# Reordering the passage from attention to the experts, and 39 expert tiles in place of 40

## The edit

SyncE no longer waits for the scatter of the batch before ahead of the last repack. It waits for the last batch's scatter ahead of the pads instead. On ScalarE the high halves of parts 2 and 3 move behind the last batch's own work. On VectorE the low half of part 0 moves from ahead of the chain to the gap behind the scales, and the low half of part 2 goes to GpSimd, behind the scatter. On GpSimd the inverse square root moves ahead of the low half of part 1. The number of expert tiles goes from 40 to 39, with the loop and the waits fitted to a number that isn't a multiple of four.

```diff
--- before.py
+++ after.py
@@ -41,7 +41,7 @@
 CAP = TOK + P
 DUMMY = E * CAP
 ROW = D + 4
-TILES = 40
+TILES = 39
 NOTOK = 1 << 20
 MASKED = -1e30
 
@@ -697,7 +697,6 @@
                 iterate(sp, body)
 
                 sp.wait_ge(pv_done, 4 * B * QUADS)
-                sp.wait_ge(row_out, 16 * NB * (B - 1))
                 repack(B * QUADS - 1, QUADS - 1)
                 collect(B - 1)
                 spread(B - 1)
@@ -706,6 +705,7 @@
                         sp.wait_ge(w1_lo[w - 2], 1)
                     load_w1(sp, c, w1, w, w1_in)
 
+                sp.wait_ge(row_out, 16 * NB * B)
                 sp.wait_ge(pad_ready, 1)
                 for e in range(E):
                     behind = sp.value_load(padi[0:1, e:e + 1], min_val=0, max_val=DUMMY - P)
@@ -774,9 +774,10 @@
 
                 iterate(pool, body)
                 divide(B - 1)
+                rstd(B - 1)
                 low_w1(pool, c, 1, w1_hi).then_inc(w1_lo[1], 1)
-                rstd(B - 1)
                 scatter(B - 1)
+                low_w1(pool, c, 2, w1_hi)
                 pool.wait_ge(row_out, 16 * NB * B)
 
             @block.vector
@@ -982,10 +983,8 @@
 
                 parts = tail(B - 1, B - 1, END, "end")
                 for k, f in enumerate(parts):
-                    if k == 0:
+                    if k == 11:
                         low_w1(dve, c, 0, w1_hi).then_inc(w1_lo[0], 1)
-                    if k == 11:
-                        low_w1(dve, c, 2, w1_hi)
                     f()
                     if k == len(parts) - 3:
                         pad_rows()
@@ -1053,15 +1052,15 @@
                 act.wait_ge(pv_done, 4 * B * QUADS)
                 act.wait_ge(pk_in[1], PK * (2 * B - 1))
                 act.activation(raw[1][:], psO[:], ACT.Copy).then_inc(o_out, 1)
-                for w in range(3):
+                for w in range(2):
                     high_w1(act, c, w, w1_in, w1_hi)
                 for half in range(2):
                     normal(B - 1, half)
-                for j in (4, 5):
+                for j in (4, 5, 6):
                     tail_copy(B - 1, B - 1, END, "end", j)
-                high_w1(act, c, 3, w1_in, w1_hi)
-                tail_copy(B - 1, B - 1, END, "end", 6)
                 gates(B - 1)
+                for w in range(2, 4):
+                    high_w1(act, c, w, w1_in, w1_hi)
 
             @block.tensor
             def _(pe):
@@ -1359,16 +1358,16 @@
 
             for r in range(U):
                 body(0, r)
-            with eng.Fori(1, TILES // U - 1) as i:
+            with eng.Fori(1, TILES // U) as i:
                 for r in range(U):
                     body(i, r)
-            for r in range(U):
-                body(TILES // U - 1, r)
+            for t in range(TILES - U + 1, TILES):
+                body(t // U, t % U)
 
         def ahead(i, r, k):
 
             i, r = (i + 1, r + k - U) if r + k >= U else (i, r + k)
-            return None if isinstance(i, int) and i >= TILES // U else (i, r)
+            return None if isinstance(i, int) and U * i + r >= TILES else (i, r)
 
         def expert_of(eng, t):
             return eng.value_load(c["tile_e"][0:1, bass.ds(t, 1)], min_val=0, max_val=E - 1)
@@ -1404,7 +1403,7 @@
 
                 tiles(pool, body)
                 for r in range(U):
-                    pool.wait_ge(stored[r], 16 * (TILES // U))
+                    pool.wait_ge(stored[r], 16 * ((TILES + U - 1 - r) // U))
 
             @block.scalar
             def _(act):
@@ -1490,7 +1489,7 @@
                 norm(0, 1)
                 low(0, 0)
                 tiles(dve, body)
-                result(TILES // U - 1, U - 1)
+                result((TILES - 1) // U, (TILES - 1) % U)
 
             @block.tensor
             def _(pe):
@@ -1544,7 +1543,7 @@
                 rows_T(0, 0)
                 tiles(pe, body)
                 final = pe.value_load(c["tile_w"][0:1, TILES - 1:TILES], min_val=0, max_val=(E - 1) * WIDE)
-                model(final, TILES // U - 1, U - 1)
+                model(final, (TILES - 1) // U, (TILES - 1) % U)
 
 
 def build(nc, x, ctx_1024, g_xattn, g_ffn, wq, wkv, wout, bout, w_red, wg, w1, b1, w2, b2, out):
```

## The program it belongs to

```python
x = x + tanh(g_xattn) * xattn(layernorm(x), ctx)      # 8 x 512 tokens, 256 wide, 16 heads, causal over 512 + 512 keys
# the feed-forward layer, on h = layernorm(x), all 4096 tokens
logits = (h @ w_red) @ normalised(wg).T               # 16 wide, then 8 experts
gates = softmax(logits); idx = argmax(gates); score = gates[idx]
y = gelu(h @ w1[idx] + b1[idx]) @ w2[idx] + b2[idx]   # w1: 256 x 1024, w2: 1024 x 256, one pair for each expert
x = x + tanh(g_ffn) * y * score
```

## Baseline

| | us |
|---|---|
| time, median of 3 runs (lowest, highest) | 1264.35 (1259.81, 1264.52) |
| the profiled execution's own time | 1264.11 |
| its span in the profile | 1262.4 |
| TensorE matmul busy | 1125.2 (89%) |
| VectorE busy | 831.9 (66%) |
| ScalarE busy | 711.6 (56%) |
| GpSimd busy | 345.4 (27%) |
| ScalarE's last copy out of the value sums (line 1055) ends at | 938.4 |
| GpSimd's split of part 1 (line 477) | 977.0 to 984.9 |
| last of the slots (line 904) made at | 1002.8 |
| first transposition of an expert tile (line 1500) | 1020.4 |
| last matmul of the experts ends at | 1254.4 |

### One profiled run, no edit

The page is one execution under the profiler, slowest core; times in us unless marked ns, Lnnn a source line. Parts: engine busy times, 40 slices in busy tenths (PEclk is TensorE's granted clock), DMA queues, the critical chain, the costliest instruction groups (busy, mean ns, idle before and its releaser), DMA issues. The chain is left out here.

```text
span 1262.4 us, 28537 instructions
## 1 busy us (share of the span) xinstructions
PE 1125.2 (89%) x8626; PEld 622.9 (49%) x8627; DVE 831.9 (66%) x1405; ACT 711.6 (56%) x1585; POOL 345.4 (27%) x361
## 2 busy tenths in 40 slices
PE   4998999999999999999999999999961349999997
PEld 2655554333443444444443443433311149999996
DVE  5743348777778778878778777778501626676665
ACT  2554453676676676676667667666742324444443
POOL 5643240221322323223223223133231402111111
PEclk9998997999999999999999999999975569999999
DMA  4599955665664754845745756663014456666662
GB/s 138 217 311 273 344 212 145 114 97 118 122 110 99 130 95 104 143 76 113 135 77 125 121 91 123 110 107 86 25 41 161 161 199 223 235 231 224 238 236 99
DMA packets 96228, 189.67 MB, mean 150 GB/s; under 512 B 18029, under 2 KB 58799, under 8 KB 89904
## 3 DMA queue, kind: packets, MB, share of 16 engines
q1 hardware_dynamic: 92720, 180.56, 56.0%
q0 software_dynamic: 3456, 8.46, 2.4%
HBM read 95.95 MB, written 46.88 MB: 113 GB/s over the span
## 5 line engine op out<-in xcount | busy, mean ns | idle before, releaser
L122 DVE TENSOR_REDUCE nm<-psA 128x1 f32<-128x640 f32 x500 | 502.8, 1021 | 147.5 <-PE psA L117 140.5
L1032 ACT ACTIVATE wide<-psS 128x512 f32<-128x512 f32 (+1 forms) x896 | 445.7, 575 | 190.1 <-PE psS L1087 188.1
L1087 PE MATMUL psS<-W 104*128 104x512 bf16 (+3 forms) x1024 | 288.8, 346 | 15.5 <-ACT wide L1032 14.0
L1099 PE MATMUL psO<-wide,W 128*32 128x512 f32 (+3 forms) x2048 | 226.8, 526 | 1.7 <-POOL wide L746 1.6
L115 PE MATMUL psA<-W 96*128 96x512 bf16 x500 | 193.6, 387 | 7.1 <-ACT wide L1032 3.3
L746 POOL TENSOR_SCALAR_AFFINE_SELECT wide<-wide 128x512 f32<-128x512 f32 x128 | 78.3, 635 | 438.8 <-ACT wide L1032 438.8
L1087 PEld LDWEIGHTS psS<-W 104*128 104x128 bf16 x1024 | 79.6, 97 | 229.4 <-ACT wide L1032 188.1
L1422 ACT ACTIVATE g<-fH,b1T 128x128 f32<-128x128 f32 x320 | 91.4, 368 | 118.8 <-PE fH L1511 115.8
L116 PE MATMUL psA<-W 96*128 96x128 bf16 x500 | 150.9, 302 | 0.0
L1511 PE MATMUL fH<-hh,wide 128*128 128x128 bf16 x1920 | 121.8, 221 | 5.6 <-DVE hh L1448 5.6
L1511 PEld LDWEIGHTS fH<-hh,wide 128*128 128x128 bf16 x1920 | 115.1, 99 | 7.8 <-issue 6.1
(11 more groups left out here) (176 smaller groups left out, 1222.0 us busy)
## 6 DMA issues: line engine op xcount, KB each, us to landing
wide<-W SPq DMA_DIRECT2D x40, 1024.0 KB
W<-qk_parts SPq DMA_DIRECT2D x192, 128.0 KB, 5.1
qk_parts<-part SPq DMA_DIRECT2D x16, 1152.0 KB, 6.3
v_quads<-vs SPq DMA_DIRECT2D x8, 2048.0 KB, 9.6
W<-v_quads SPq DMA_DIRECT2D x32, 512.0 KB, 7.1
W<-qk_parts SPq DMA_DIRECT2D x192, 64.0 KB, 4.6
stage<-in_L_ffn_w_dram SPq DMA_DIRECT2D x16, 512.0 KB, 4.0
wide<-in_L_ffn_w_dram SPq DMA_DIRECT2D x4, 2048.0 KB, 7.9
```

Of the source, the lines that this page charges most:

```text
L122: return dve.tensor_reduce(c[f"nm{q % 2}"][:, i, h:h + 1], ps[:, 0:TM + (i + 1) * P], AX.X, ALU.max, negate=True)
L1032: act.activation(pr[g % 2][:, h, 512 * k:512 * k + width(bank)], psS[cols_r.bank(kind, "exp", q, u, k)][:, 0:width(bank)], ACT.Exp).then_i ...
L1087: ins = pe.matmul(ps[:, at:at + nq], ks[q][0:SROWS + MROWS, h, kb * P:(kb + 1) * P], qs[q][0:SROWS + MROWS, h, q0:T], start=True, stop=True)
L1099: ins = pe.matmul(psO[32 * h:32 * h + 32, q0:T], vq[q][:, kb, h, :], pr[g % 2][:, h, at:at + T - q0], start=kb == 0, stop=kb == KB - 1)
```

## A guess before measuring

The prediction took a serial chain from last attention batch to first expert tile as the bound, with TensorE nearly idle, then TensorE for every expert tile. 1264.35 - 10 (passage) - 5.5 (tile) gave 1248.8, forecast 1249 us, range 1244 to 1256.

## Measured

Faster: a run takes 1.6% less time than it did.

The changed kernel takes 1242.37 us (1241.79 to 1243.51) beside 1264.42 us (1259.81 to 1264.52) for the kernel before: a ratio of 0.9835, interval 0.9812 to 0.9859. It is 22 us faster. The forecast of 1249 us had the direction right and about 70% of the size, and its range began at 1244.

What follows compares the result with a forecast made beforehand.

Steps and rivals of the forecast that it cites:

- The repack starts when its data is there: Head of the last batch's chain: last repack starts at the scalar copy's end, 938.4 us, not 943.59; gains 5.0 us.
- The splits leave the chain, ScalarE's second high half then paces it: Additions to row normalisation: additions no longer behind VectorE's 4.43 us split; ScalarE free at 971.9 against 988.82 us, 16.9 ahead.
- From the slots to the end of the passage: After routing: pads follow the scatter, ending near 1003.5 us against about 1014 before; net gain of the passage 10 us.
- Routing takes as long as it did: Between normalised rows and slots: routing time unchanged, so slots come near 986 instead of 1002.8 us.
- The last splits exclude each other, and end with the pads: Passage end: GpSimd's split until about 999.4 us, then VectorE's 4.41 us, ending near 1003.8; pads near 1003.5.
- One tile less: Expert stretch, bound by TensorE: one tile of 74 matmuls goes, 5.6 us by rate, 5.5 us in the sum.
- The strongest way to the other side: GpSimd's two 7.9 us splits, excluding VectorE's, delay routing, weight loads and last split by 22 us or more: about 1271 us.

## Looking back

### Why the prediction had the direction right and the size too small

The kernel went from 1264.42 to 1242.37 us, 22 us, where 15.5 us were forecast. The passage, from the start of ScalarE's last attention copy to the first transposition of an expert tile, went from 82.58 to 68.48 us. The main cause of the measured gain is that the last batch's chain no longer stands behind work that isn't its own. ScalarE begins to normalise the last rows 17.2 us earlier after its last attention copy (33.84 against 51.03 us). Two removals make that up. With only the wait for the earlier scatter put back ahead of the repack, the rows come 4.8 us later. With only the two low-half splits put back ahead of the additions and of the inverse square root, they come 12.1 us later, and the time rises to 1256 us. Together that is 16.9 of the 17.2 us. Behind the rows 3.1 us of it are lost again on the way to the experts, which leaves 14.1. The expert tile that was left out gives another 5.0 us.

Step by step:

- **The repack starts when its data is there: forecast 5.0 us.** Right. It started 5.1 us earlier behind the last copy, and the edit that put the wait back cost 4.8 us at the normalised rows.
- **The splits leave the chain, ScalarE's second high half then paces it: forecast 16.9 us in all.** Right. It was 17.2 us. ScalarE went from the high half (966.60 + 3.62 us) straight to the rows at 970.12 us. The scales were ready at 967.4 us, 3 us ahead of the forecast's 970.6, and that gained nothing, since ScalarE was still busy.
- **From the slots to the end of the passage: forecast to give back 6.6 us (16.8 at the slots, 10.2 at the end).** This is the step that failed. It gave back 4.1 us: 18.2 us ahead at the slots, 14.1 at the first transposition. The forecast ended the old passage at about 1014 us, with the landing of the scatter. The landing was indeed at 1013.9 us, but GpSimd waited for it, and GpSimd's own leaving takes 2.68 us from that point. All engines passed on at 1016.9 us, and the first row load came 3.84 us behind the landing. In the changed kernel GpSimd's leaving starts at the end of its split (996.8 us) and is over at 999.5 us, before the pads land (1001.04 us), so it costs nothing there: the first row load came 1.15 us behind the landing. With GpSimd made the last engine again, the first row load came 3.9 us behind the landing, 2.7 us more. The prediction had no term for this, and it is 2.7 of the 4.1 us by which it undersized the passage (14.1 in place of 10); with it the forecast's 6.6 us given back would have been 3.9. The other 1.4 us stood at the slots already (18.2 in place of 16.8).
- **Routing takes as long as it did.** Nearly. In the first profiled execution the slots came another 1.0 us sooner, because TensorE's granted clock was 1.00 during the logits matmuls (1.05 us in place of 1.87 at the clock of 0.50). In a second measurement's profile the clock stayed at 0.50 there, and that gain was gone. It belongs to the run.
- **The last splits exclude each other, and end with the pads.** Right. VectorE's split was held until GpSimd's ended at 996.76 us, and it ended itself at 1001.06 us, beside the pads at 1001.04. The Trainium skill, "SBUF — State Buffer", section Who interferes with whom, calls the pair of ports that VectorE and GpSimd share an exclusive lock, for which a VectorE instruction with two SBUF inputs contends with a GpSimd instruction that reads SBUF. The split is such an instruction on both engines. The trace agrees: 10.01 us for a split that takes 4.42 us alone, of which 5.7 us passed before GpSimd's was over.
- **One tile less: forecast 5.5 us.** Slightly too much (its own rows, 74 of 1326 matmuls in 100 us, gave 5.6): 5.0 us in the traces, from the first expert transposition to the last matmul. With 40 tiles in the changed kernel that stretch was 234.43 us, with 39 it was 228.5 to 229.3 us.
- **What was left in the medians.** Of the 6.6 us between forecast and measured gain, 4.1 are the passage and -0.5 the tile. 1.5 us lie ahead of the passage, where nothing was changed; eight traces with the same attention code reach the start of the passage anywhere from 933.15 to 937.79 us, and why is open. 1.5 us more are the medians against the profiled executions. A second measurement of the same two kernels gave a difference of 15.9 us. That this is close to the forecast's 15.5 is luck and not a confirmation, since the trace taken with it gives 13.4 us for the passage and 5.6 us for the tile. All these gains are counted against one trace of the kernel before, of an execution of 1264.11 us, 3.2 to 4.4 us above the medians that this kernel had on two chips later. So the change is worth 16 to 22 us by the times and 19 us by the traces; how the rest divides between chip, clock and chance is open.

The strongest way to the other side, that the splits of GpSimd and VectorE exclude each other and GpSimd's delays the routing, was real, but not in the order that was shipped. With VectorE's split alone ahead of the chain, GpSimd's split started 0.05 us before VectorE's copy of the scales and held it for 7.90 us. The whole gain of the change was lost (1259.87 us, ratio 1.0001 to before), with 39 tiles. In the changed kernel the copy was done at 967.3 us, and GpSimd's split came 3 us later (1.8 us in the second trace), because it waits for ScalarE's second high half. It was itself held by VectorE's split and took 9.21 us in place of 7.9, but it was over at 979.5 us, before the routing's first work on VectorE (980.10).

That the pads behind the scatter cost time of their own was not tried apart. They and VectorE's last split ended within 0.02 us of each other, so taking away one alone should bring little; that is argued and not shown. Nor were two other parts of the change run alone: ScalarE's high halves of parts 2 and 3 behind the last batch's own work, and the low half of part 2 on GpSimd.

### What to carry to other kernels

Between two stages, list for each engine the fill-in work that stands ahead of the chain, and what it waits for: a 4.4 us split in the wrong place cost 17 us here, nearly half by its own wait and most of the rest because GpSimd's split then started 0.05 us ahead of a short VectorE copy and held it for 7.90 us. Long two-input operations on GpSimd belong where VectorE has no short copies or casts of the chain left to do. At the end of a stage ask which engine leaves last: GpSimd's leaving cost 2.7 us here when it was the last, and nothing when its last work ended 4.3 us before the pads had landed.

### What the runs showed of the hardware

- GpSimd took 2.68 us to drain at the end of its block in the kernel before and where it was made to leave last, and its drain was over 2.7 us behind the end of its last split in the changed kernel and in the two with a split put ahead. SyncE's drain took 0.007 us.
- With GpSimd last, waiting for the last landing, the first row load of the next block came 3.8 and 3.9 us behind that landing, and 1.15 us with VectorE and SyncE last.
- A VectorE copy of 4 elements per partition took 7.90 us beside a GpSimd split of 7.91 us that had started 0.05 us earlier, and 0.17 us without one. A cast of the same size took 4.36 and 4.46 us behind a split under way.
- It goes the other way too: GpSimd's indirect scatter issue, 0.96 us by itself, took 4.57 us in the kernel before, ending 0.8 us after VectorE's 4.41 us split. There is one such case in the traces.
- Additions of VectorE from PSUM and SBUF took their usual 0.42 us beside GpSimd's split in the kernel before and in the one with both splits ahead, where the cast was held.
